# Row passes of a graph network on one core: the one-hot builder reads its constant from SBUF instead of PSUM, and the freed PSUM bank becomes a second psY

## The chip, the cores and the metric

The kernel runs on 1 core of one Trainium2 chip. The metric is the device time of one execution in microseconds. Of the kernel before there are three timed runs: 7092.05, 7099.6 and 7102.12 us, median 7099.6 us.

## The reference, cut to what matters

The kernel computes a layer of a graph network, an LSTM, a second (attention) graph layer and a routed mixture of experts. The change touches the first layer alone: two hypergraph convolutions over 106,250 edges and 6,250 nodes of 256 values. Each convolution is two sums over edges, and each sum (a "row pass" here) gathers one row for each edge and adds it to the row of its destination:

```python
edge_feat = b_inv[:, None] * jax.ops.segment_sum(xw[src], he, num_segments=num_edges)
out = d_inv[:, None] * jax.ops.segment_sum(edge_feat[he], src, num_segments=num_nodes)
return out + b
```

A scaling by the degree, a bias, a PReLU, and, after the second convolution, an addition and a layer norm follow.

## The kernel before, in words

`stage_row_pass` is called four times: s1 and s3 of kind "edge", s2 of kind "mid", s4 of kind "last" (passes one to four). The destinations are sorted, so the edges are cut into 832 tiles of 128, and eight tiles make a group (104 groups). Each engine has its own program, and semaphores order them:

- GpSimd issues one indirect gather for each tile (`indirect_dma_start`, L306): 128 rows of 256 values from the table in HBM to `rows` in SBUF. The row numbers come from `ids`, in SBUF. It runs 832 of them in a row and only waits for a free place in `rows` (32 tiles).
- VectorE builds a one-hot matrix for each group (`one_group`, L451): 128x1024 values, each a comparison of `iota` (0 to 127, broadcast over eight tiles) with `rel` (the destination, relative to the group's first). It works three groups ahead.
- TensorE multiplies the one-hots with the rows and sums in PSUM (`part`, L563); the row that the group shares with the group before comes in with L551 and L571.
- ScalarE copies the sum to SBUF (`raw`, L353), and VectorE finishes the group (`finish`): inverse degree (L408, L410), then scaling (L413, "edge") or scaling and bias (L419) with PReLU (L425, L426) and, in "last", additions (L424, L434) and the norm (L436 to L446). Right behind `finish` of one group it builds the one-hot of the group three further on.
- In "mid", TensorE transposes the result (`turn`, L529, into `psT`) and multiplies it with the next weights (`make`, L536, into `psY`), and ScalarE copies that out (`copy_made`, L335). `psY` is one bank, so `make` waits until the product before was copied.
- SyncE stores the finished rows.

PSUM has eight banks here: four `part`, two `psT`, one `psY` and one, `fixed`, that holds constants: at the start of each pass VectorE copies `iota` into it (L373), and in "mid" and "last" the bias too (L375). L451 reads `iota` from it and L419 the bias; `rel`, `raw` and every output are in SBUF.

The attention stage, later in the same kernel, has the same shape of work: gathers on GpSimd (L1423), a weighting on VectorE with both inputs in SBUF (L1625, 128x1024), and a one-hot (L1631, 128x512) that compares `cst["iota"]` in SBUF with `rel` in SBUF.

Of the kernel before, what the change touches and what calls it, by code (L numbers as in the profile page):

```python
# [13 lines left out]
ALU = mybir.AluOpType  # L14
ACT = mybir.ActivationFunctionType
AX = mybir.AxisListType

P = 128
N = 6250
D = 256  # L20
NB = 49
# [6 lines left out]
JT = 8  # L28
# [169 lines left out]
def stage_row_pass(nc, cst, name, kind, table, to, degrees=None, w=None, bias=None, own=None, acc=None):  # L198
# [11 lines left out]
    OG, LA = 4, 3  # L210
# [4 lines left out]
    with ExitStack() as ctx:  # L215
        m = Mem(nc, ctx)
# [5 lines left out]
        low, inv = m.sb(f"{name}_low", [P, D]), m.sb(f"{name}_inv", [P, 1])  # L222
        window = [m.sb(f"{name}_window{b}", [P, 3, P]) for b in range(2)]
        part = [m.ps(f"{name}_part{b}", [P, 512]) for b in range(4)]
        fixed = m.ps(f"{name}_fixed", [P, 512])
        iota = fixed[:, 0:P]
        if bias is not None:
            bias_row, bias = bias, fixed[:, P:P + D]
        if turns:
            psT = [m.ps(f"{name}_psT{b}", [P, 512]) for b in range(2)]  # L230
        if kind == "mid":
            turned_x = [m.sb(f"{name}_xT{b}", [P, 2, P]) for b in range(2)]
            psY = m.ps(f"{name}_psY", [P, 512])
            y = [m.sb(f"{name}_y{b}", [P, D]) for b in range(2)]
            fill = m.sb(f"{name}_fill", [P, NT * H8])
            by_block = m.sb(f"{name}_by_block", [NB, P])
            deg, total, upto, none = (m.sb(f"{name}_{n}", [P, NB]) for n in ("deg", "total", "upto", "none"))
# [4 lines left out]
            var, std, rstd = (m.sb(f"{name}_{n}", [P, 1]) for n in ("var", "std", "rstd"))  # L242
        rows_in = [m.sem(f"{name}_rows_in{i}") for i in range(RT // G4)]
        summed, group_done, raw_ready = m.sem(f"{name}_summed"), m.sem(f"{name}_group_done"), m.sem(f"{name}_raw_ready")
        held = m.sem(f"{name}_held")
        onehot_ready, cleared = m.sem(f"{name}_onehot_ready"), m.sem(f"{name}_cleared")
        v, inverting, scaled = m.sem(f"{name}_v"), m.sem(f"{name}_inverting"), m.sem(f"{name}_scaled")
        ready, stored = m.sem(f"{name}_ready"), m.sem(f"{name}_stored")
# [61 lines left out]
        @block.scalar  # L310
        def _(act):
            act.sem_inc(raw_ready, 4)
            act.sem_inc(turned_out, 2)
            act.sem_inc(made_out, 2)
            if kind == "mid":
                act.dma_start(by_block[:], degrees[0:NP_, :].rearrange("(b p) o -> b (p o)", p=P)).then_inc(deg_in, 16)
                act.activation(fill[:], cst["ones"][:, 0:1].to_broadcast([P, NT * H8]), ACT.Copy, scale=-BIG
                               ).then_inc(filled, 1)
                act.wait_ge(filled, 1)
                act.dma_start(cst["runs"].rearrange("(p t) h -> p (t h)", p=P), fill[:]).then_inc(fill_stored, 16)  # L320
            def copy_turned(k, b, at):
                act.wait_ge(turned, k + 3)
                if kind == "mid":
                    act.wait_ge(made, k + 1)
                if kind == "last":
                    act.wait_ge(turned_out, k + 2)
                act.sem_inc(issue, 1)
                put = turned_x[b][:] if kind == "mid" else acc[:, 0:2, bass.ds(at, P)]
                act.activation(put, psT[b][:, 0:D].rearrange("p (k n) -> p k n", k=2), ACT.Copy).then_inc(turned_out, 1)  # L329

            def copy_made(k, b):
                act.wait_ge(made, k + 3)
                act.wait_ge(stored, 16 * k + 16)
                act.sem_inc(issue, 1)
                act.activation(y[b][:], psY[:, 0:D], ACT.Copy).then_inc(made_out, 1)  # L335

            def round_of(i, opening):
                first = None
                if kind == "last":
                    first = windows(mybir.EngineType.Activation, 0, 2) if opening else \  # L340
                        windows(mybir.EngineType.Activation, RG * i - 2, RG)
                for u in range(RG):
                    g = RG * i + u
                    if turns and not (opening and u < 2):
                        copy_turned(g - 2, u % 2, first and first[u - 2 if opening else u])
                    if kind == "mid" and not (opening and u < 3):
                        copy_made(g - 3, (u + 1) % 2)
                    act.wait_ge(group_done, g + 1)
                    act.wait_ge(scaled, g + 1)
                    if per_store == 32:  # L350
                        act.wait_ge(stored, per_store * g + per_store)
                    act.sem_inc(issue, 1)
                    act.activation(raw[u][:, 0:D + 1], part[u][:, 0:D + 1], ACT.Copy).then_inc(raw_ready, 1)  # L353
                    if kind == "last":
                        act.wait_ge(std_in, g + 1)
                        act.activation(std[:], var[:], ACT.Sqrt).then_inc(std_ready, 1)

            round_of(0, True)
            with act.Fori(1, ROUNDS) as i:
                round_of(i, False)  # L360
            first = windows(mybir.EngineType.Activation, NJ - 2, 2) if kind == "last" else None
            for g in range(NJ, NJ + 3):
                if turns and g < NJ + 2:
                    copy_turned(g - 2, g % 2, first and first[g - NJ])
                if kind == "mid":
                    copy_made(g - 3, (g + 1) % 2)
            if kind == "mid":
                act.wait_ge(fill_stored, 16)

        @block.vector  # L370
        def _(dve):
            dve.sem_inc(scaled, 4)
            dve.tensor_copy(iota, cst["iota"][:]).then_inc(held, 1)  # L373
            if bias is not None:
                dve.tensor_copy(bias, bias_row[:]).then_inc(held, 1)  # L375
            dve.wait_ge(held, 1 if bias is None else 2)

            def count_starts():
                dve.wait_ge(deg_turned, 1)
                dve.tensor_copy(deg[:], psT[0][:, 0:NB]).then_inc(deg_v, 1)  # L380
                dve.wait_ge(deg_v, 1)
                dve.tensor_scalar(none[:], deg[:], 0.0, float(EP), ALU.is_equal, ALU.mult).then_inc(deg_v, 1)
                dve.wait_ge(deg_turned, 2)
                dve.tensor_copy(total[:], psY[:, 0:NB]).then_inc(deg_v, 1)
                dve.wait_ge(deg_v, 3)
                dve.tensor_tensor_scan(upto[:], cst["ones"][:, 0:NB], total[:], 0.0, ALU.mult, ALU.add
                                       ).then_inc(deg_v, 1)
                dve.wait_ge(deg_v, 4)
                dve.tensor_tensor(upto[:], upto[:], total[:], ALU.subtract).then_inc(deg_v, 1)
                dve.wait_ge(deg_v, 5)  # L390
                dve.tensor_tensor(upto[:], upto[:], none[:], ALU.add).then_inc(deg_v, 1)
                dve.wait_ge(deg_v, 6)
                dve.tensor_tensor(cst["start"][:], upto[:], psT[1][:, 0:NB], ALU.add).then_inc(deg_v, 1)

            def finish(g, u):

                b = u % 2
                at = [0]

                def link(ins):  # L400
                    at[0] += 1
                    ins.then_inc(v, 1)
                    dve.wait_ge(v, NV * g + at[0])
# [12 lines left out]
                    dve.wait_ge(turned, g + 1)  # L416
                if kind == "last":
                    dve.wait_ge(stored, 16 * g + 16)
                link(dve.scalar_tensor_tensor(out=x[b][:], in0=raw[u][:, 0:D], scalar=inv[:, 0:1], in1=bias,  # L419
                                              op0=ALU.mult, op1=ALU.add))  # L420
                dve.sem_inc(scaled, 1)
                if kind == "last":
# [25 lines left out]
                dve.wait_ge(ready, g + 1)  # L448

            def one_group(g, u):  # L450
                dve.tensor_tensor(onehot[:, u % OG], iota.unsqueeze(1).to_broadcast([P, JT, P]),  # L451
                                  cst["rel"][:, 1, bass.ds(JT * g, JT)].unsqueeze(2).to_broadcast([P, JT, P]),
                                  ALU.is_equal).then_inc(onehot_ready, 1)
                dve.tensor_copy(sel[:, u % OG, 0:1], cst["shared"][:, bass.ds(g, 1)]).then_inc(onehot_ready, 1)
# [56 lines left out]
        def _(pe):  # L511
# [4 lines left out]
            def count_starts():  # L516
                pe.wait_ge(deg_in, 16)
                pe.transpose(psT[0][:, 0:NB], by_block[:], cst["ident"][0:NB, 0:NB]).then_inc(deg_turned, 1)
                pe.wait_ge(deg_v, 1)
                pe.matmul(psY[:, 0:NB], cst["ones"][:], deg[:], start=True, stop=True)  # L520
                pe.matmul(psT[1][:, 0:NB], cst["before"][:], deg[:], start=True, stop=True).then_inc(deg_turned, 1)
                pe.wait_ge(deg_v, 7)

            def turn(g, b):
# [6 lines left out]

            def make(g, b):
                pe.wait_ge(turned_out, g + 3)
                pe.wait_ge(made_out, g + 2)
                for k in range(2):
                    ins = pe.matmul(psY[:, 0:D], turned_x[b][:, k, :], w[:, k, :], start=(k == 0), stop=(k == 1))  # L536
                ins.then_inc(made, 1)

            def make_and_turn(g, u, opening=False):
# [1966 lines left out]
```

## Time and profile before

| what | us | share of the span |
|---|---|---|
| profiled execution, its own time | 7099.6 | |
| its span | 7098.0 | 100% |
| TensorE, matmuls busy | 4508.8 | 64% |
| GpSimd busy | 4587.1 | 65% |
| VectorE busy | 2746.4 | 39% |
| ScalarE busy | 959.5 | 14% |

The profiled execution is the median run. The share of GpSimd is the gathers in the main: L306, 3328 instructions, 3173.0 us busy with 953 ns each. The time in which an engine waits is not in these shares, and an engine that isn't the bound of a stage may wait at no cost; so each stage has to be read by itself. In the timeline a row gives the start, the duration and the instruction, and what stands in brackets is how long the engine sat idle before it and who ended that. A time like 5602.37 is from the span's start. In the table of stretches the columns are the stretch and its length, the busy time of TensorE's matmuls, TensorE's weight loads, VectorE, ScalarE and GpSimd (each with its instructions), TensorE's granted clock as a share of full speed, the busy share of the DMA engines, and GB/s. In a row of a group the numbers behind the count are busy us in total, mean ns of one, and idle time ahead of them.

### The profile page before, as it was taken

What the parts mean: (1) busy time and instruction counts of PE and PEld (TensorE: products, weight loads), DVE (VectorE), ACT (ScalarE), POOL (GpSimd) and SP (SyncE); (2) the same over time, 40 slices, a digit from 0 to 9 for tenths busy, and PEclk for the clock granted to TensorE, in tenths of its full rate; (3) what the DMA queues carried; (4) which work ended last, traced back from release to release, by engine and by line L of the source; (5) the groups of instructions that cost most, each with busy time, mean ns of one, the idle gap of its engine ahead of it and who ended that gap; (6) DMA issues with size and microseconds to landing.
All of it is one profiled execution on the core that took longest, in us unless ns stands there. A gap on an engine that the chain in (4) does not pass through costs nothing. (4 is left out here: it accounts for less than half of the span.)

```text
span 7098.0 us, 77997 instructions
## 1 busy us (share of the span) xinstructions
PE 4508.8 (64%) x18874; PEld 3583.0 (50%) x18874; DVE 2746.4 (39%) x7381; ACT 959.5 (14%) x2757; POOL 4587.1 (65%) x4610
## 2 busy tenths in 40 slices
PE   4655555666665665565656565999645666666489
PEld 3444444555554444444444444999433444444377
DVE  3111111222222111112555554222655666666644
ACT  2000000111110000000000001433220000000333
POOL 2777776777776777777777775111237777776545
PEclk8777887888887778777878887999776777777699
DMA  5888887444443444443544443070054444443455
GB/s 141 116 119 119 118 117 122 117 117 116 118 117 106 117 118 118 118 117 115 144 141 143 142 143 114 0 226 0 19 146 125 122 122 122 122 121 107 141 88 88
DMA packets 485563, 820.77 MB, mean 116 GB/s; under 512 B 108459, under 2 KB 344100, under 8 KB 485100
## 3 DMA queue, kind: packets, MB, share of 16 engines
q0 software_dynamic: 223760, 583.20, 36.9%
q1 hardware_dynamic: 261436, 232.51, 10.7%
q10 hardware_dynamic: 200, 3.43, 0.1%
q14 instruction: 135, 1.11, 0.1%
q8 instruction: 32, 0.52, 0.0%
HBM read 649.02 MB, written 170.02 MB: 115 GB/s over the span
## 5 line engine op out<-in xcount | busy, mean ns | idle before, releaser
L306 POOL DMA_INDIRECT s_rows<-table,ids x3328 | 3173.0, 953 | 1112.2 <-issue 982.4
L563 PE MATMUL s_part<-s_rows,s_onehot 128*128 128x257 f32 x6656 | 2212.0, 498 | 1627.3 <-DMA s_rows<-table,ids 1596.0
L563 PEld LDWEIGHTS s_part<-s_rows,s_onehot 128*128 128x128 f32 x6656 | 1640.8, 256 | 2101.8 <-issue 1441.8
L1423 POOL DMA_INDIRECT at_rows<-h_t,ids x832 | 977.8, 1175 | 303.9 <-issue 252.0
L408 DVE TENSOR_SCALAR s_inv<-s_raw 128x1 f32<-128x1 f32 x416 | 64.0, 154 | 2697.9 <-ACT s_raw L353 2697.9
L1804 PE MATMUL at_part<-at_rows,at_onehot 128*128 128x264 f32 x1664 | 583.3, 485 | 4.0 <-DVE at_onehot L1631 4.0
L451 DVE TENSOR_TENSOR s_onehot<-s_fixed,rel 128x1024 f32<-128x1024 f32 x416 | 507.6, 1221 | 64.0 <-DVE s_row L446 28.6
L353 ACT ACTIVATE s_raw<-s_part 128x257 f32<-128x257 f32 x416 | 160.6, 386 | 2351.1 <-PE s_part L563 2041.2
L1039 POOL COPY acc<-h 128x125 f32 x160 | 66.6, 417 | 558.0 <-DVE h L1067 558.0
L1804 PEld LDWEIGHTS at_part<-at_rows,at_onehot 128*128 128x128 f32 x1664 | 366.1, 238 | 69.8 <-issue 4.1
L2230 POOL DMA_INDIRECT out<-ex_y,ex_ids x112 | 179.7, 1604 | 163.8 <-DMA out<-ex_y,ex_ids 99.7
L1625 DVE TENSOR_TENSOR at_rows<-at_rows 128x1024 f32<-128x1024 f32 x208 | 252.5, 1214 | 37.5 <-issue 37.4
L571 PE MATMUL s_part<-s_rows,s_sel 128*128 128x257 f32 x824 | 246.0, 380 | 0.0
L1744 PE MATMUL at_ps_z<-ident,at_zc 128*128 128x128 f32 x52 | 24.5, 471 | 327.0 <-ACT at_zc L1435 327.0
L1744 PEld LDWEIGHTS at_ps_z<-ident,at_zc 128*128 128x128 f32 x52 | 9.5, 182 | 360.9 <-issue 308.7
L984 PE MATMUL sw_ps<-xs,wih 128*128 x1600 | 189.8, 278 | 1.2 <-PEq L940 1.2
L984 PEld LDWEIGHTS sw_ps<-xs,wih 128*128 128x128 f32 x1600 | 185.5, 195 | 1.4 <-issue 1.4
L1905 POOL DMA_INDIRECT xs_d<-ro_f,ro_pos x98 | 96.7, 987 | 117.3 <-DVE ro_pos L2113 88.3
L571 PEld LDWEIGHTS s_part<-s_rows,s_sel 128*128 128x128 f32 x824 | 156.9, 190 | 21.6
L329 ACT ACTIVATE s_xT<-s_psT 128x256 f32<-128x256 f32 x104 | 39.8, 383 | 813.1 <-PE s_psT L529 813.1
L536 PE MATMUL s_psY<-w,s_xT 128*128 128x256 f32 x416 | 148.3, 494 | 1.9 <-ACT s_y L335 1.9
L1631 DVE TENSOR_TENSOR at_onehot<-iota,rel 128x512 f32<-128x512 f32 x208 | 141.2, 679 | 0.0
(357 smaller groups left out, 5637.1 us busy)
## 6 DMA issues: line engine op xcount, KB each, us to landing
s_rows<-table,ids POOLq DMA_INDIRECT x3328, 2.8
xs_d<-blank SPq DMA_DIRECT2D x38, 1032.0 KB, 13.2
table<-s_x SPq DMA_DIRECT2D x208, 128.0 KB, 2.5
ex_x<-xs_d SPq DMA_DIRECT2D x60, 258.0 KB, 3.3
table<-s_y SPq DMA_DIRECT2D x104, 128.0 KB, 2.2
s_at_node<-in_x SPq DMA_DIRECT2D x104, 128.0 KB
s_at_node<-xn_d SPq DMA_DIRECT2D x104, 128.0 KB
x_d<-s_x SPq DMA_DIRECT2D x104, 128.0 KB, 2.5
```

Source lines behind the costliest of these rows:

```text
L306: pool.indirect_dma_start(rows[:, t % RT, 0:D], None, table[0:NP_, :], bass.IndirectOffsetOnAxis(cst["ids"][:, t:t + 1], 0)).then_inc(rows ...
L353: act.activation(raw[u][:, 0:D + 1], part[u][:, 0:D + 1], ACT.Copy).then_inc(raw_ready, 1)
L451: dve.tensor_tensor(onehot[:, u % OG], iota.unsqueeze(1).to_broadcast([P, JT, P]), cst["rel"][:, 1, bass.ds(JT * g, JT)].unsqueeze(2).to_b ...
L536: ins = pe.matmul(psY[:, 0:D], turned_x[b][:, k, :], w[:, k, :], start=(k == 0), stop=(k == 1))
L563: ins = pe.matmul(part[u][:, 0:D + 1], onehot[:, u, t % JT, :], rows[:, t, 0:D + 1], start=False, stop=(t == JT * u + JT - 1))
L571: pe.matmul(part[(u + 1) % 4][:, 0:D + 1], sel[:, (u + 1) % OG, :], rows[:, t, 0:D + 1], start=True, stop=False).then_inc(summed, 1)
L984: pe.matmul(ps[u][half][:, q * C:(q + 1) * C], wih[:, kk, col:col + P], xs[:, kk, bass.ds(step, 1), :].rearrange("p a c -> p (a c)"), star ...
L1423: pool.indirect_dma_start(rows[:, t % AHEAD, :], None, table, bass.IndirectOffsetOnAxis(cst["ids"][:, t:t + 1], 0)).then_inc(rows_in[t % A ...
L1625: dve.tensor_tensor(rv[:, :, 0:D].rearrange("p t (h d) -> p t h d", h=H8), rv[:, :, 0:D].rearrange("p t (h d) -> p t h d", h=H8), rv[:, :, ...
L1631: dve.tensor_tensor(onehot[:, t:t + G4, :], cst["iota"][:].unsqueeze(1).to_broadcast([P, G4, P]), rel[:, bass.ds(TIT * n + t, G4)].unsquee ...
L1804: ins = pe.matmul(part[k][:, 0:W], onehot[:, t, :], row, start=(t % JT == 0), stop=False)
L2230: pool.indirect_dma_start(out, bass.IndirectOffsetOnAxis(ids[u][:, c:c + 1], 0), y[u][:, c, :], None, compute_op=ALU.add).then_inc(added[u ...
```

## The change

`iota` and the bias are no longer copied into PSUM; L451 and L419 read them from SBUF, where they were already. The bank of `fixed` becomes a second `psY`: `make` and `copy_made` alternate between the two, and `make` waits for the product before the last instead of the last (`g + 1` for `g + 2`). In `count_starts`, which runs once, one small product goes to the second `psY` instead of the second `psT`. The semaphore `held` goes with the copies.

```diff
--- before.py
+++ after.py
@@ -222,15 +222,11 @@
         low, inv = m.sb(f"{name}_low", [P, D]), m.sb(f"{name}_inv", [P, 1])
         window = [m.sb(f"{name}_window{b}", [P, 3, P]) for b in range(2)]
         part = [m.ps(f"{name}_part{b}", [P, 512]) for b in range(4)]
-        fixed = m.ps(f"{name}_fixed", [P, 512])
-        iota = fixed[:, 0:P]
-        if bias is not None:
-            bias_row, bias = bias, fixed[:, P:P + D]
         if turns:
             psT = [m.ps(f"{name}_psT{b}", [P, 512]) for b in range(2)]
         if kind == "mid":
             turned_x = [m.sb(f"{name}_xT{b}", [P, 2, P]) for b in range(2)]
-            psY = m.ps(f"{name}_psY", [P, 512])
+            psY = [m.ps(f"{name}_psY{b}", [P, 512]) for b in range(2)]
             y = [m.sb(f"{name}_y{b}", [P, D]) for b in range(2)]
             fill = m.sb(f"{name}_fill", [P, NT * H8])
             by_block = m.sb(f"{name}_by_block", [NB, P])
@@ -242,7 +238,6 @@
             var, std, rstd = (m.sb(f"{name}_{n}", [P, 1]) for n in ("var", "std", "rstd"))
         rows_in = [m.sem(f"{name}_rows_in{i}") for i in range(RT // G4)]
         summed, group_done, raw_ready = m.sem(f"{name}_summed"), m.sem(f"{name}_group_done"), m.sem(f"{name}_raw_ready")
-        held = m.sem(f"{name}_held")
         onehot_ready, cleared = m.sem(f"{name}_onehot_ready"), m.sem(f"{name}_cleared")
         v, inverting, scaled = m.sem(f"{name}_v"), m.sem(f"{name}_inverting"), m.sem(f"{name}_scaled")
         ready, stored = m.sem(f"{name}_ready"), m.sem(f"{name}_stored")
@@ -332,7 +327,7 @@
                 act.wait_ge(made, k + 3)
                 act.wait_ge(stored, 16 * k + 16)
                 act.sem_inc(issue, 1)
-                act.activation(y[b][:], psY[:, 0:D], ACT.Copy).then_inc(made_out, 1)
+                act.activation(y[b][:], psY[b][:, 0:D], ACT.Copy).then_inc(made_out, 1)
 
             def round_of(i, opening):
                 first = None
@@ -370,10 +365,6 @@
         @block.vector
         def _(dve):
             dve.sem_inc(scaled, 4)
-            dve.tensor_copy(iota, cst["iota"][:]).then_inc(held, 1)
-            if bias is not None:
-                dve.tensor_copy(bias, bias_row[:]).then_inc(held, 1)
-            dve.wait_ge(held, 1 if bias is None else 2)
 
             def count_starts():
                 dve.wait_ge(deg_turned, 1)
@@ -381,7 +372,7 @@
                 dve.wait_ge(deg_v, 1)
                 dve.tensor_scalar(none[:], deg[:], 0.0, float(EP), ALU.is_equal, ALU.mult).then_inc(deg_v, 1)
                 dve.wait_ge(deg_turned, 2)
-                dve.tensor_copy(total[:], psY[:, 0:NB]).then_inc(deg_v, 1)
+                dve.tensor_copy(total[:], psY[0][:, 0:NB]).then_inc(deg_v, 1)
                 dve.wait_ge(deg_v, 3)
                 dve.tensor_tensor_scan(upto[:], cst["ones"][:, 0:NB], total[:], 0.0, ALU.mult, ALU.add
                                        ).then_inc(deg_v, 1)
@@ -390,7 +381,7 @@
                 dve.wait_ge(deg_v, 5)
                 dve.tensor_tensor(upto[:], upto[:], none[:], ALU.add).then_inc(deg_v, 1)
                 dve.wait_ge(deg_v, 6)
-                dve.tensor_tensor(cst["start"][:], upto[:], psT[1][:, 0:NB], ALU.add).then_inc(deg_v, 1)
+                dve.tensor_tensor(cst["start"][:], upto[:], psY[1][:, 0:NB], ALU.add).then_inc(deg_v, 1)
 
             def finish(g, u):
 
@@ -416,7 +407,7 @@
                     dve.wait_ge(turned, g + 1)
                 if kind == "last":
                     dve.wait_ge(stored, 16 * g + 16)
-                link(dve.scalar_tensor_tensor(out=x[b][:], in0=raw[u][:, 0:D], scalar=inv[:, 0:1], in1=bias,
+                link(dve.scalar_tensor_tensor(out=x[b][:], in0=raw[u][:, 0:D], scalar=inv[:, 0:1], in1=bias[:],
                                               op0=ALU.mult, op1=ALU.add))
                 dve.sem_inc(scaled, 1)
                 if kind == "last":
@@ -448,7 +439,7 @@
                 dve.wait_ge(ready, g + 1)
 
             def one_group(g, u):
-                dve.tensor_tensor(onehot[:, u % OG], iota.unsqueeze(1).to_broadcast([P, JT, P]),
+                dve.tensor_tensor(onehot[:, u % OG], cst["iota"][:].unsqueeze(1).to_broadcast([P, JT, P]),
                                   cst["rel"][:, 1, bass.ds(JT * g, JT)].unsqueeze(2).to_broadcast([P, JT, P]),
                                   ALU.is_equal).then_inc(onehot_ready, 1)
                 dve.tensor_copy(sel[:, u % OG, 0:1], cst["shared"][:, bass.ds(g, 1)]).then_inc(onehot_ready, 1)
@@ -517,8 +508,8 @@
                 pe.wait_ge(deg_in, 16)
                 pe.transpose(psT[0][:, 0:NB], by_block[:], cst["ident"][0:NB, 0:NB]).then_inc(deg_turned, 1)
                 pe.wait_ge(deg_v, 1)
-                pe.matmul(psY[:, 0:NB], cst["ones"][:], deg[:], start=True, stop=True)
-                pe.matmul(psT[1][:, 0:NB], cst["before"][:], deg[:], start=True, stop=True).then_inc(deg_turned, 1)
+                pe.matmul(psY[0][:, 0:NB], cst["ones"][:], deg[:], start=True, stop=True)
+                pe.matmul(psY[1][:, 0:NB], cst["before"][:], deg[:], start=True, stop=True).then_inc(deg_turned, 1)
                 pe.wait_ge(deg_v, 7)
 
             def turn(g, b):
@@ -531,9 +522,9 @@
 
             def make(g, b):
                 pe.wait_ge(turned_out, g + 3)
-                pe.wait_ge(made_out, g + 2)
+                pe.wait_ge(made_out, g + 1)
                 for k in range(2):
-                    ins = pe.matmul(psY[:, 0:D], turned_x[b][:, k, :], w[:, k, :], start=(k == 0), stop=(k == 1))
+                    ins = pe.matmul(psY[b][:, 0:D], turned_x[b][:, k, :], w[:, k, :], start=(k == 0), stop=(k == 1))
                 ins.then_inc(made, 1)
 
             def make_and_turn(g, u, opening=False):
```

## Rows read from the trace of the kernel before

**Rows 1.** Stretches, gather loops of passes one to four, then attention: length, busy time (x instructions)

```profile
139.70:1181.60 1041.90, 603.41 (x1854) 467.78 (x1855) 199.00 (x516) 39.40 (x102) 788.62 (x832) 0.78 0.86 117
1205.00:2253.10 1048.10, 684.55 (x2463) 540.71 (x2463) 299.10 (x731) 111.71 (x305) 794.82 (x832) 0.83 0.41 120
2274.90:3315.90 1041.00, 617.70 (x1856) 476.95 (x1856) 199.14 (x519) 39.78 (x103) 787.71 (x832) 0.79 0.40 118
3329.10:4384.20 1055.10, 616.19 (x2058) 476.83 (x2058) 528.26 (x1437) 98.67 (x306) 801.83 (x832) 0.82 0.49 142
5302.50:6534.00 1231.50, 728.62 (x2588) 507.63 (x2588) 809.40 (x2176) 112.36 (x456) 977.73 (x832) 0.72 0.45 124
```

**Rows 2.** Waits of GpSimd and TensorE, whole span: total, times, longest

```profile
POOL s_rows L306 <- issue: 982.4, 3224, 0.3
...
PE s_part L563 <- DMA s_rows<-table,ids: 1596.0, 401, 11.8
...
PE s_part L551 <- DMA s_rows<-table,ids: 51.5, 3, 17.7
```

**Rows 3.** Timeline of one group in pass one: start, duration, instruction

```profile
1004.00 0.95 POOL L306 DMA_INDIRECT s_rows<-table,ids  x1 [0.30 <-issue]
...
1004.80 0.35 DVE L413 TENSOR_SCALAR s_x<-s_raw,s_inv 128x256 f32<-128x256 f32 x1
1005.07 1.22 DVE L451 TENSOR_TENSOR s_onehot<-s_fixed,rel 128x1024 f32<-128x1024 f32 x1
1005.25 0.94 POOL L306 DMA_INDIRECT s_rows<-table,ids  x1 [0.30 <-issue]
```

**Rows 4.** Timeline in the attention stage, a first place

```profile
5601.11 0.95 POOL L1423 DMA_INDIRECT at_rows<-h_t,ids  x1 [0.30 <-issue]
...
5601.60 1.20 DVE L1625 TENSOR_TENSOR at_rows<-at_rows 128x1024 f32<-128x1024 f32 x1
...
5602.37 1.87 POOL L1423 DMA_INDIRECT at_rows<-h_t,ids  x1 [0.30 <-issue]
...
5602.73 0.67 DVE L1631 TENSOR_TENSOR at_onehot<-iota,rel 128x512 f32<-128x512 f32 x1
```

**Rows 5.** Timeline in the attention stage, a second place

```profile
5605.62 1.22 DVE L1625 TENSOR_TENSOR at_rows<-at_rows 128x1024 f32<-128x1024 f32 x1
5605.80 1.86 POOL L1423 DMA_INDIRECT at_rows<-h_t,ids  x1 [0.30 <-issue]
...
5606.76 0.68 DVE L1631 TENSOR_TENSOR at_onehot<-iota,rel 128x512 f32<-128x512 f32 x1
```

**Rows 6.** Timeline in pass two, two places: a short operation just ahead of a gather

```profile
1475.22 0.48 DVE L426 SCALAR_TENSOR_TENSOR s_x<-s_x,s_low 128x256 f32<-128x256 f32 x1
1475.25 0.95 POOL L306 DMA_INDIRECT s_rows<-table,ids  x1 [0.30 <-issue]
...
2171.25 0.43 DVE L426 SCALAR_TENSOR_TENSOR s_x<-s_x,s_low 128x256 f32<-128x256 f32 x1
2171.30 1.19 POOL L306 DMA_INDIRECT s_rows<-table,ids  x1 [0.30 <-issue]
```

**Rows 7.** Groups of VectorE instructions in the attention stage

```profile
L1625 DVE TENSOR_TENSOR at_rows<-at_rows 128x1024 f32<-128x1024 f32 x200 | 242.8, 1214 | 37.5 <-issue 37.4
L1631 DVE TENSOR_TENSOR at_onehot<-iota,rel 128x512 f32<-128x512 f32 x200 | 135.8, 679 | 0.0
```

**Rows 8.** Groups of VectorE instructions in pass two

```profile
L451 DVE TENSOR_TENSOR s_onehot<-s_fixed,rel 128x1024 f32<-128x1024 f32 x104 | 127.3, 1225 | 25.7 <-DVE s_x L426 25.5
L419 DVE SCALAR_TENSOR_TENSOR s_x<-s_raw,s_inv,s_fixed 128x256 f32<-128x256 f32 x104 | 50.0, 481 | 8.0
L426 DVE SCALAR_TENSOR_TENSOR s_x<-s_x,s_low 128x256 f32<-128x256 f32 x104 | 44.6, 429 | 3.6
```

**Rows 9.** TensorE with psY in pass two; the copy of iota, one line

```profile
L536 PE MATMUL s_psY<-w,s_xT 128*128 128x256 f32 x416 | 148.3, 494 | 1.9 <-ACT s_y L335 1.9
...
L373 DVE COPY s_fixed<-iota x4: 295/295/295, 138.8 to 3328.3; 128x128 f32<-128x128 f32 x4
```

## The prediction, made before the change was run

> **What bounds the kernel now.** The first thing to read is the table of stretches [rows 1]. In each of the four row passes GpSimd issues 832 gathers in 1041.0 to 1055.1 us, which is 1.25 us a gather: 0.95 us in the instruction and 0.30 us to the next. The second is the list of waits [rows 2]: the gathers wait for nothing but those 0.3 us (3224 times, 982.4 us, put down to issue), never for a place in the buffer, while TensorE waits 1596.0 us for gathered rows. So GpSimd's instruction stream sets the length of the passes, from the first gather to the last, and TensorE (603 to 685 us busy of some 1045) and VectorE (199 to 528 us) have room. Whatever lengthens a gather is paid in full; whatever shortens TensorE's or VectorE's work is paid nothing. Four passes times 104 groups of eight gathers make 416 groups of 10.0 us.
>
> The third thing to read is how long a gather takes, by what VectorE does beside it. In pass one the one-hot builder runs 1.22 us, with `iota` in PSUM and `rel` in SBUF, and the gather that starts 0.18 us into it takes 0.94 us, as if it weren't there [rows 3]. The attention stage issues as many gathers, 832, but GpSimd is busy 977.73 us with them instead of 788 [rows 1]. There L1625 and L1631 have both inputs in SBUF. A gather that starts 0.18 us behind the start of L1625 takes 1.86 us and ends at 5607.66, that is 0.82 us behind the end of L1625 (5606.84) [rows 5]. One that starts within L1625 at 5602.37 takes 1.87 us and ends at 5604.24, 0.84 us behind the end of L1631 (5603.40) [rows 4]: here the second operation, which began 0.07 us before the first ended, kept it out as well. L1631 is the form that L451 gets by this change: `iota` broadcast from SBUF against `rel` in SBUF. The gather at 5601.11, with L1625 starting 0.49 us after it, took its 0.95 us. So the gather needs something early, after some 0.95 - 0.82 = 0.13 us; if a VectorE operation with two inputs in SBUF has it by then, the gather stands until that one ends and goes on for 0.82 us. How far ahead VectorE must be is seen in pass two: an operation started 0.05 us ahead of the gather holds it (1.19 us), one 0.03 us ahead doesn't (0.95 us) [rows 6].
>
> **The one-hot, L451.** Its own duration should stay: 1225 ns now with one input in PSUM [rows 8], 1214 ns for as many elements with both in SBUF [rows 7]. What it does to GpSimd is new. Of a 1.22 us operation, 0.05 us at the front and 0.13 us at the end don't count, so a gather that starts in a window of 1.04 us is held, by 0 to 1.04 us, evenly. Gathers start every 1.25 us, so an operation catches at most one, and with phases evenly spread the mean is 1.04 x 1.04 / (2 x 1.25) = 0.43 us. Times 416: 180 us. Bounds: 0 if every one-hot fell where it catches nothing, 416 x 1.04 = 433 us if each held a gather for its whole window. A second way to the price needs no phases: attention's gathers cost 977.73 - 788 = 190 us more, for 242.8 + 135.8 = 378.6 us of L1625 and L1631 [rows 7], 0.50 us a microsecond; L451 is busy 416 x 1.22 = 508 us, which gives 254 us. Spread over all 809 us of VectorE's work there it is 0.23 a microsecond, or 119 us. I take the 180 us, since it rests on the same durations and spacing as the passes have; attention's pairs run back to back and hold longer.
>
> The delay isn't absorbed: behind the held gather stand all later gathers in GpSimd's queue, then their landing, TensorE's sums, ScalarE's copy, VectorE's `finish` and SyncE's store. VectorE builds the one-hot three groups ahead and has long idled, so it isn't late itself.
>
> The Trainium skill speaks of this in "SBUF — State Buffer", section "Who interferes with whom": an operation with two SBUF inputs contends with GpSimd's reads, but it infers that descriptor generation needs the write side, and that a `tensor_tensor` therefore doesn't stall a DMA issued from GpSimd. By that inference the sum here would be 0; by the rows above it is 180 us, and the trace disagrees with the inference (1.86 us against 0.95 us), while it agrees with the contention.
>
> **The bias in L419 (passes two and four).** 208 times, 481 ns now; the neighbour L426, of the same kind with both inputs in SBUF, takes 429 ns [rows 8]. So VectorE saves 208 x 0.05 = 11 us, beside GpSimd's stream, worth nothing (if that cover were gone, 11 us). It now can hold a gather too: window 0.43 - 0.18 = 0.25 us, 0.25 x 0.25 / 2.5 = 0.025 us, times 208 makes 5 us; bounds 0 and 208 x 0.25 = 52 us. I take 5.
>
> **The removed copies.** Four of `iota` at 0.295 us [rows 9], two of the bias with twice the elements, at most 0.59 us: 2.4 us at most. They stand ahead of the first one-hots, while TensorE waits for the first gathers to land (51.5 us in three passes [rows 2]): 0, and 2.4 us if that cover were gone. At the start of a pass three or four one-hots run in a row; each is counted above.
>
> **The second psY.** TensorE waits 1.9 us in all for ScalarE's copy of `psY` ahead of `make` [rows 9], because the products come 10 us apart. That is the most the second bank can give, and it lies in TensorE's slack or the last groups of pass two: 0. The small product moved in `count_starts` runs once, 0.
>
> **Sum.** 180 + 5 + 0 + 0 = 185 us. The profiled execution took 7099.6 us, which is also the median of the three runs; 7099.6 + 185 = 7284.6, so 7285 us, 2.6% slower. Its own range: phases somewhat uneven on the low side (two thirds of 180 us, 7225 us), the price by attention's ratio on the high side (254 + 5, 7359 us).
>
> **Rivals.**
> - Held through the pair. In passes one and three L451 starts 0.08 us before L413 ends [rows 3], and L413 too may hold a gather. Whether a waiting gather gets in between two such operations goes both ways: at 5602.37 it didn't, at 5605.80 it did, with L1631 starting 0.08 us before the end of L1625 [rows 4, 5]. That overlap is that of L413 and L451, so I expect it to get in. If not, the pair holds for 0.35 + 1.22 - 0.08 = 1.49 us, less 0.18 is 1.31, less half a spacing is 0.68 us, 0.25 more in 208 groups: 52 us. The first one-hots of a pass would hold one gather up to 4 x 1.2 us in place of four times 0.43, some 3 us in each pass, 12 in all. 7285 + 64 = 7349 us.
> - Locked phases. A group is finished at a set distance behind its last gather, so all one-hots of a pass may fall at the same phase. For it: that distance is the sum of the same steps each time. Against: TensorE's clock changes from 0.78 to 0.83 of full speed between passes and within them [rows 1], which shifts the distance. Locked at the dear end up to 7099.6 + 433 + 5 = 7538 us; at the cheap end down to 7105 us.
> - The gathers aren't held, 7100 us, no change: the other side of my forecast. It would need the hold in attention to come from L1625 alone, or from what the gather there carries, and to be absent with `iota` as the broadcast operand. Against it stands 5602.37, where the end of L1631 set the gather's end [rows 4]. It decides if fewer than 14 us of the 185 arise, that is under 0.034 us a one-hot. The inference of the skill leads to the same.
> - Faster. Second bank and copies in full: 1.9 + 2.4 = 4.3 us, 7095 us, within 0.2% still; to be faster by more something must shorten the gathers themselves, for which no row speaks.
>
> **How the numbers follow.** 0.2% (14 us) is about what a measurement of this kernel can tell from no change. Chances: the forecast 0.68, held through the pair 0.14, locked phases 0.08, not held 0.07, faster 0.03. The three first are slower, 0.90 (a lock so cheap that it stays within 14 us is worth less than 0.01); same 0.07; faster 0.03. The range runs from 7225 to 7385 us: below it lie not held, faster and the cheap locks, above it the dear locks and the pair together with the ratio of attention.
>
> **What would show it.** In the profile after, L306 should have a mean of about 953 + 185 / 3328 = 1009 ns (3358 us busy in all), a median still near 0.95 us and a maximum near 2 us. About eight in ten one-hots should have a held gather that ends 0.82 us behind the end of L451. L451 stays at 1.21 to 1.23 us, L419 falls to 0.43 us, and the idle time between gathers stays at 0.30 us; the attention stage doesn't move. Pass one and three should grow by 45 us, two and four by 48. The prediction is wrong if gathers keep 0.95 us beside L451, or if their sum grows and the span doesn't.

## The result and the profile after

The changed kernel takes 7258.4 us (median of 4 runs, 7251.83 to 7262.59), the kernel before, on the same chip, 7095.8 us: a ratio of 1.0228, 95% interval 1.021 to 1.0246. That is 163 us slower. The span of the profiled execution grew from 7098.0 to 7255.1 us.

The stretches of the changed kernel, the gather loops of passes one to four and attention, with the columns of [rows 1]:

```profile
137.90:1227.50 1089.60, 599.01 (x1856) 464.68 (x1856) 200.05 (x519) 39.87 (x103) 836.39 (x832) 0.77 0.82 112
1251.80:2341.50 1089.70, 687.64 (x2463) 543.63 (x2463) 301.16 (x732) 111.76 (x305) 836.52 (x832) 0.82 0.40 115
2361.80:3451.00 1089.20, 606.14 (x1856) 468.77 (x1856) 199.74 (x518) 39.88 (x103) 836.03 (x832) 0.78 0.39 112
3464.50:4546.00 1081.50, 619.27 (x2058) 479.39 (x2058) 535.16 (x1444) 99.07 (x306) 828.28 (x832) 0.81 0.48 138
5461.30:6693.00 1231.70, 728.66 (x2588) 505.56 (x2588) 811.88 (x2176) 112.52 (x456) 978.47 (x832) 0.72 0.45 124
```

GpSimd's busy time (the column ahead of the last three) rose by 47.8, 41.7, 48.3 and 26.5 us, 164.3 in all, and the stretches by 47.7, 41.6, 48.2 and 26.4 us. So what the gathers gained in length is the whole loss. TensorE, VectorE and ScalarE are busy nearly as before, and attention stayed (977.73 and 978.47 us). Two groups of the page of the changed kernel, the gathers and the one-hot:

```profile
L301 POOL DMA_INDIRECT s_rows<-table,ids x3328 | 3337.3, 1003 | 1111.3 <-issue 967.9
L442 DVE TENSOR_TENSOR s_onehot<-iota,rel 128x1024 f32<-128x1024 f32 x416 | 510.5, 1228 | 63.6 <-DVE s_row L437 28.6
```

The mean of a gather went from 953 to 1003 ns. That isn't an even lengthening, as the gather's own row shows (its durations are minimum, median and maximum):

```profile
L301 POOL DMA_INDIRECT s_rows<-table,ids x3328: 944/947/2006, 137.9 to 4545.1; - x196
```

The timeline of the changed kernel in pass one, where [rows 3] had a gather that nothing touched:

```profile
300.19 0.95 POOL L301 DMA_INDIRECT s_rows<-table,ids  x1 [0.30 <-issue]
...
301.10 0.35 DVE L404 TENSOR_SCALAR s_x<-s_raw,s_inv 128x256 f32<-128x256 f32 x1
301.37 1.22 DVE L442 TENSOR_TENSOR s_onehot<-iota,rel 128x1024 f32<-128x1024 f32 x1
301.44 1.96 POOL L301 DMA_INDIRECT s_rows<-table,ids  x1 [0.30 <-issue]
```

The one-hot ends at 302.59 us, the gather at 303.40 us, 0.81 us later. I followed each gather over 965 ns to the VectorE instruction that ended some 0.82 us before it: one-hots held 327 gathers, for 46.8, 38.1, 47.4 and 27.6 us in the four passes, 159.9 us in all; the bias addition held 44 gathers, for 4.8 us in pass two and 1.7 us in pass four. ("Held" means here: the gather took longer than the 0.95 us of one that nothing touched.)

### The profile page after: what moved, and what is told of

Same layout as the page of the kernel before. It is cut to its first block and busy times, and to the rows that moved or that the text cites. A ratio compares the mean times of both kernels' runs of the same rounds, so it can differ in the third digit from the quotient of the medians.

```text
span 7255.1 us, 78015 instructions
## 1 busy us (share of the span) xinstructions
PE 4491.0 (62%) x18874; PEld 3567.0 (49%) x18874; DVE 2751.6 (38%) x7375; ACT 961.2 (13%) x2757; POOL 4754.5 (66%) x4610
## 5 line engine op out<-in xcount | busy, mean ns | idle before, releaser
L301 POOL DMA_INDIRECT s_rows<-table,ids x3328 | 3337.3, 1003 | 1111.3 <-issue 967.9
L442 DVE TENSOR_TENSOR s_onehot<-iota,rel 128x1024 f32<-128x1024 f32 x416 | 510.5, 1228 | 63.6 <-DVE s_row L437 28.6
```

Of the source, the lines that this page charges most:

```text
L301: pool.indirect_dma_start(rows[:, t % RT, 0:D], None, table[0:NP_, :], bass.IndirectOffsetOnAxis(cst["ids"][:, t:t + 1], 0)).then_inc(rows ...
L442: dve.tensor_tensor(onehot[:, u % OG], cst["iota"][:].unsqueeze(1).to_broadcast([P, JT, P]), cst["rel"][:, 1, bass.ds(JT * g, JT)].unsquee ...
```

## The experiments

Ratios are to the kernel before, run on the same chip, with their 95% intervals.

**One edit at a time.** First `iota` alone from SBUF, then the bias alone, everything else as before:

```diff
-dve.tensor_tensor(onehot[:, u % OG], iota.unsqueeze(1).to_broadcast([P, JT, P]),
+dve.tensor_tensor(onehot[:, u % OG], cst["iota"][:].unsqueeze(1).to_broadcast([P, JT, P]),
```

> The kernel before with one edit: L451 reads iota from SBUF; the bias stays in PSUM, the copies and the one psY stay. My theory (the one-hot with two SBUF inputs holds the gather that starts within it): nearly all of the change's loss is here. The changed kernel's gathers are busy 3337.3 us against 3173.0 before; L451 alone should bring them to some 3330 us and the time to 1.020 to 1.023 of before. Rival 1 (the bias or the second psY costs a good part): 1.010 to 1.018. Rival 2 (the removed copies had hidden a gain): more than 1.024.

Measured 7264.3 us, 1.0234 (1.0217 to 1.0251). The gathers are busy 3340.7 us. Both are a little above what was expected. The one-hot's operand carries the whole loss within the noise: 1.0234 and 1.0228 can't be told apart, and a gain of a few us hidden in the removed copies isn't excluded by this interval.

```diff
-link(dve.scalar_tensor_tensor(out=x[b][:], in0=raw[u][:, 0:D], scalar=inv[:, 0:1], in1=bias,
+link(dve.scalar_tensor_tensor(out=x[b][:], in0=raw[u][:, 0:D], scalar=inv[:, 0:1], in1=bias_row[:],
```

> The kernel before with the other edit alone: L419 reads the bias from SBUF in passes two and four, 208 times; iota stays in PSUM. My theory: a window of 0.25 us catches a gather seldom and shortly; 5 us, ratio 1.000 to 1.0015, the gathers' busy time from 3173.0 to some 3178 us. Rival: any operation with two SBUF inputs holds the gather beside it for its whole length, 208 x 0.25 = 52 us, ratio 1.007.

Measured 7100.9 us, 1.0006 (0.9996 to 1.0016); gathers busy 3175.9 us, 3 us more. So the rival of 52 us falls; between 0 and 5 us the times don't decide.

**The second psY.** The changed kernel with one bank (the small product of `count_starts` goes back to `psT`):

```diff
-psY = [m.ps(f"{name}_psY{b}", [P, 512]) for b in range(2)]
+psY = [m.ps(f"{name}_psY", [P, 512])] * 2
...
-pe.wait_ge(made_out, g + 1)
+pe.wait_ge(made_out, g + 2)
```

> The changed kernel with one psY bank, and the waits as before. Theory: the second bank is worth nothing, 1.022 to 1.025 of before, the same as the changed kernel. Rival: the second bank gives pass two something back, so that without it the time is over 1.026.

Measured 7262.7 us, 1.0228 (1.0211 to 1.0246), the ratio of the changed kernel itself. The second bank is worth nothing here.

**How the hold grows with the length of an operation.** The same one-hot in pieces, both inputs in SBUF (here two; the other run has four of two tiles each):

```diff
-dve.tensor_tensor(onehot[:, u % OG], cst["iota"][:].unsqueeze(1).to_broadcast([P, JT, P]),
-                  cst["rel"][:, 1, bass.ds(JT * g, JT)].unsqueeze(2).to_broadcast([P, JT, P]),
-                  ALU.is_equal).then_inc(onehot_ready, 1)
+for c in range(0, JT, 4):
+    ins = dve.tensor_tensor(onehot[:, u % OG, c:c + 4], cst["iota"][:].unsqueeze(1).to_broadcast([P, 4, P]),
+                            cst["rel"][:, 1, bass.ds(JT * g + c, 4)].unsqueeze(2).to_broadcast([P, 4, P]),
+                            ALU.is_equal)
+ins.then_inc(onehot_ready, 1)
```

> The changed kernel with its one-hot built in two operations of 512 elements in place of one of 1024, both inputs in SBUF. My theory: the hold goes by the square of what is left of an operation after 0.18 us, and a gather gets in between two back-to-back operations. Two windows of 0.50 us: 2 x 0.5 x 0.5 / 2.5 = 0.20 us a group in place of 0.43, so the one-hots' cost falls from some 160 to some 75 us and the time to 1.010 to 1.013 of before. Rival 1 (in proportion to VectorE's time with two SBUF inputs, which grows from 1.22 to 1.36 us a group): 1.025. Rival 2 (no gather gets in between two back-to-back operations, so the pair holds for 1.28 us): 1.023 to 1.026.

> The changed kernel with its one-hot built in four operations of 256 elements, some 0.43 us each. My theory: four windows of 0.25 us, 4 x 0.25 x 0.25 / 2.5 = 0.10 us a group, some 40 us in all, ratio 1.005 to 1.008. Rival 1 (in proportion to time, 1.72 us a group): 1.031. Rival 2 (the four hold as one block of 1.47 us): 1.035 to 1.042.

Measured: two pieces 7185.6 us, 1.0127 (1.011 to 1.0144); four pieces 7132.1 us, 1.0044 (1.0027 to 1.0061). VectorE works longer (540.0 and 596.3 us with the one-hots in place of 510.5) and the kernel gets faster, so the cost isn't in proportion to VectorE's time, and back-to-back pieces don't hold as one. The one-hots' share of the holds is 73.7 us with two pieces and 32.5 us with four, against 83 and 42 us by the square of what is left of each piece behind its first 0.18 us (0.50 and 0.25 us). Four pieces thus came out below the expected 1.005 to 1.008. The square is an average over phases and fits only in the sum: with two pieces the passes cost 26.1, 12.6, 25.8 and 9.1 us, where it gives 20.8 us for each. The timeline with two pieces, in pass three (the row with x2 is both pieces, 0.68 us each):

```profile
2418.01 1.28 DVE L443 TENSOR_TENSOR s_onehot<-iota,rel 128x512 f32<-128x512 f32 x2
2418.13 1.38 POOL L301 DMA_INDIRECT s_rows<-table,ids  x1 [0.30 <-issue]
```

The gather ends at 2419.51 us, 0.82 us behind the end of the first piece (2418.69), while the second ran on to 2419.29: it got in between. So did all 157 gathers of that run that a first piece held.

**Reads or writes.** The kernel before, with one operation more in passes one and three, two inputs in SBUF and its result in PSUM:

```diff
+if kind == "edge":
+    dve.wait_ge(spared, g + 1)
+    dve.tensor_tensor(spare[:], cst["iota"][:].unsqueeze(1).to_broadcast([P, JT, P]),
+                      cst["rel"][:, 1, bass.ds(JT * g, JT)].unsqueeze(2).to_broadcast([P, JT, P]),
+                      ALU.is_equal).then_inc(spared, 1)
```

> The kernel before, with an operation more on VectorE behind each one-hot of passes one and three (208 in all): the same comparison once more, but with both inputs in SBUF and its result to a spare PSUM tile that nobody reads. L451 itself keeps iota in PSUM. It tells whether the gather is held by what VectorE reads or by where it writes. If by the two reads from SBUF: the gathers of passes one and three are held as in the changed kernel, each of these passes some 40 to 50 us longer, ratio 1.011 to 1.014. If a write to SBUF were needed (the inference that a gather's descriptors want the write side): no gather longer, ratio 0.999 to 1.001, since VectorE has room for 1.2 us more a group.

Measured 7185.3 us, 1.0119 (1.0102 to 1.0136). Its stretches of passes one and two, with GpSimd's busy time, the clock, the DMA share and GB/s:

```profile
140.20:1233.20 1093.00, 839.71 (x832) 0.77 0.80 112
1256.00:2304.30 1048.30, 795.01 (x832) 0.83 0.41 120
```

Pass one, with the spare operation, costs 51 us more in GpSimd than before; pass two, without, is as it was (794.82 and 795.01). The spare operation writes nothing to SBUF. L451 of the kernel before, with one SBUF input and its output in SBUF, holds nothing: 365 gathers started within it, and their median is 0.946 us, the longest 0.98 us. So for this comparison it is the second read from SBUF that holds a gather, and no write to SBUF is needed.

For other operations a second input isn't needed. L413 (a scaling by one value for each partition) has one tensor as input and goes from SBUF to SBUF; in pass one of the kernel before it held 12 gathers, for 0.8 us in all:

```profile
400.22 0.35 DVE L413 TENSOR_SCALAR s_x<-s_raw,s_inv 128x256 f32<-128x256 f32 x1
400.33 1.07 POOL L306 DMA_INDIRECT s_rows<-table,ids  x1 [0.30 <-issue]
400.49 1.22 DVE L451 TENSOR_TENSOR s_onehot<-s_fixed,rel 128x1024 f32<-128x1024 f32 x1
```

The gather ends at 401.40 us, 0.83 us behind the end of L413 (400.57), and L451, which ran on, didn't touch it. No run takes this operation's input or output out of SBUF alone, so which of its accesses holds the gather stays open.

**Why pass four lost less.** Its one-hots cost 27.6 us where 0.43 us each make 45. Two runs take away what could set the phase, both on the changed kernel. In the first the intermediate x of pass four lies in a PSUM tile `xp`; L410 writes it and L415 to L417 and L425 read it there:

```diff
+t = xp[:, 0:D] if kind == "last" else x[b][:]
...
-link(dve.tensor_tensor(x[b][:], x[b][:], at_node[b][:, 1, :], ALU.add))
+link(dve.tensor_tensor(t, t, at_node[b][:, 1, :], ALU.add))
```

> The changed kernel, with the intermediate x of pass four in a PSUM tile, so that L415, L417 and L425 of the changed kernel (the additions and the PReLU) have one SBUF input each and hold no gather; the one-hot still holds. In the changed kernel pass four lost only 26 us in place of some 48. Theory (locked phase): a gather held by L417 starts the next ones at a set distance, so that the one-hot 2.6 us later meets them at a cheap place; without that hold the one-hots of pass four cost 38 to 47 us as in the other passes, and GpSimd's gathers of pass four stay at 825 to 836 us busy (828.3 in the changed kernel). Rival (the cheap phase comes from the length of the steps alone): the one-hots go on costing 28 us and the other holds (12 us) vanish, 814 to 819 us. Time: 1.022 to 1.025 by the first, 1.020 to 1.021 by the second.

Measured 7256.7 us, 1.022 (1.0203 to 1.0237); pass four's gathers busy 824.46 us, of which one-hots hold 33.2. The one-hots' cost is neither 28 nor 38 to 47 us. Pass three, which this edit doesn't touch, went from 47.4 to 52.3 us in the same run, so 5.6 us more may be chance: the holds of L417 were a small part of the cause at most. In the changed kernel 30 of the one-hots of pass four held nothing because a gather had started less than 0.03 us behind them, too early to be held, and the next one came over 1.2 us behind them (in one group there was only the latter); here it is still 25.

In the second run the last scaling of the norm, L437, reads from PSUM as well:

```diff
+link(dve.tensor_tensor(xp[:, D:2 * D], t, at_node[b][:, 0, :], ALU.add))
...
-dve.tensor_scalar(row[b][:], x[b][:], mv[:, 0:1], rstd[:, 0:1], ALU.subtract, ALU.mult
+dve.tensor_scalar(row[b][:], xp[:, D:2 * D], mv[:, 0:1], rstd[:, 0:1], ALU.subtract, ALU.mult
```

> The changed kernel with the intermediates of pass four in PSUM as in the run before that, and besides a second copy of x in PSUM (one operation of 256 elements more a group) from which the last scaling of the norm (L446 of the kernel before, a tensor_scalar with SBUF in and out) reads. In the changed kernel that operation takes 0.41 us in most groups and over 0.45 us in 31, and in 27 of these 31 the next gather starts over 1.2 us behind the one-hot, where nothing is held. Theory: a gather holds this operation back and so puts the one-hot just behind a gather's start, at the cheap phase; read from PSUM it is not held back, the phases spread and the one-hots of pass four cost 38 to 46 us in place of 27.6 (33.2 with the intermediates alone in PSUM); pass four's gathers are busy 828 to 836 us. Rival (the cheap phase comes from the fixed length of the steps): the gathers starting over 1.2 us behind stay at 20 to 30 of 104, and the one-hots' cost at 28 to 34 us. Time: 1.022 to 1.026 by either, so the profile decides.

Measured 7267.1 us, 1.0235 (1.0219 to 1.0252). The stretch of pass four, first of the run with x in PSUM, then of this one:

```profile
3470.60:4548.30 1077.70, 824.46 (x832) 0.80 0.48 139
```

```profile
3470.20:4566.00 1095.80, 842.58 (x832) 0.79 0.47 137
```

The one-hots hold for 52.8 us now, spread over all phases, and only 6 are in the free place. That is more than the expected 38 to 46 us, as the gathers' 842.58 us are more than 828 to 836: the cheap phase is gone, but its size without it was forecast too low. The run changes more than the one read: the added operation (0.43 us) and the scaling, longer when it reads from PSUM (mean 543 ns in place of 467), move the phase too, and the run doesn't part these. The timeline of the changed kernel in pass four shows what the scaling does there:

```profile
3734.37 0.95 POOL L301 DMA_INDIRECT s_rows<-table,ids  x1 [0.30 <-issue]
...
3734.86 0.58 DVE L437 TENSOR_SCALAR s_row<-s_x,s_mv,s_rstd 128x256 f32<-128x256 f32 x1
3735.60 1.28 DVE L442 TENSOR_TENSOR s_onehot<-iota,rel 128x1024 f32<-128x1024 f32 x1 [0.16 <-DVE s_row L437]
3735.62 0.95 POOL L301 DMA_INDIRECT s_rows<-table,ids  x1 [0.30 <-issue]
```

L437 takes 0.58 us beside the gather in place of 0.41, and the one-hot starts 0.16 us behind its end, 1.23 us behind that gather's start and 0.02 us ahead of the next, which is too late to hold it. This is so in 27 of the 30 groups: L437 took 0.57 to 0.66 us, and whether it had started 0.41 or 0.50 us behind the gather, it ended 1.07 us behind the gather's start, so that every one of these one-hots began 0.02 to 0.03 us ahead of the next gather. The held-back scaling thus puts them all at one phase; these rows, more than the run, show it.

**The same cure elsewhere.** Attention has both kinds of two-input operations in the kernel before. Here its constant, its weights and the intermediates of a finished group go to one PSUM bank:

```diff
+dve.tensor_copy(wt, rv[:, :, D:W]).then_inc(put, 1)
+dve.wait_ge(put, TIT // G4 * n + t // G4 + 1)
...
-                  rv[:, :, D:W].unsqueeze(3).to_broadcast([P, G4, H8, D // H8]),
+                  wt.unsqueeze(3).to_broadcast([P, G4, H8, D // H8]),
...
-dve.tensor_tensor(onehot[:, t:t + G4, :], cst["iota"][:].unsqueeze(1).to_broadcast([P, G4, P]),
+dve.tensor_tensor(onehot[:, t:t + G4, :], iota.unsqueeze(1).to_broadcast([P, G4, P]),
```

> The kernel before with the attention stage treated as the row passes were: iota copied once to PSUM and read from there by L1631, the weights of L1625 copied to PSUM ahead of it (a small copy more for each of 208 operations), and the finishing of a group (L1654 to L1664) with its intermediates in PSUM, so that none of these has two SBUF inputs. The row passes are untouched. Theory: of the 190 us that the gathers of attention cost more than those of a row pass, what L1625, L1631, L1660 and L1664 hold goes, 150 to 180 us; ratio 0.975 to 0.980, the gathers' mean from 1175 to some 960 to 990 ns. Rival 1 (the gathers of attention are longer because their rows are 264 wide or their table lies elsewhere): ratio 0.998 to 1.002. Rival 2 (VectorE, with the copies on top, becomes the bound): 0.985 to 1.01.

Measured 6948.4 us, 0.9782 (0.9766 to 0.9798). The gathers of attention, and its weighting, in that run:

```profile
L1427 POOL DMA_INDIRECT at_rows<-h_t,ids x832 | 811.3, 975 | 304.6 <-issue 245.3
...
L1634 DVE TENSOR_TENSOR at_rows<-at_rows,at_held 128x1024 f32<-128x1024 f32 x208 | 254.1, 1222 | 22.3
```

A gather takes 975 ns in place of 1175; 166 us of the 190 are gone, for 208 small copies more on VectorE. What else lengthened these gathers, the width of their rows for one, is at most the remaining 24 us.

> The kernel before, with the attention stage as in the run that put its constants and intermediates in PSUM (0.978 of before), and besides the intermediates of pass four in PSUM. Pass four's gathers are held for some 14 us in the kernel before; theory: that goes too, 0.9755 to 0.9775. Rival: VectorE's steps in pass four, longer by the PSUM accesses, or new phases give it back: 0.978 to 0.980.

It is the edit above together with the PSUM intermediate of pass four (`xp`, as in the run on pass four, but on the kernel before). Measured 6930.2 us, 0.9768 (0.9754 to 0.9781). Pass four's gathers are busy 788.3 us in place of 801.8. Its median lies 18 us below that of the attention edit alone, but on another chip, where the kernel before was 6 us faster as well; as ratios the two intervals overlap, so the times don't show the second gain. The gathers' busy time does.

## Why the prediction came out as it did

- **GpSimd's stream is the bound, and a longer gather is paid in full.** Shown: 164.3 us more busy time, stretches longer by as much, a span longer by 157.1 us (the rest of the kernel gave some 7 us back, for which no run looks). The idle time between gathers stayed at 0.30 us.
- **The one-hot holds a gather by its second read from SBUF.** Shown by the edit alone (1.0234) and by the spare operation that writes to PSUM (1.0119). The rival, no hold with `iota` as the broadcast operand, fell. So did the inference in the Trainium skill, "SBUF — State Buffer", section "Who interferes with whom", that a `tensor_tensor` leaves a DMA issued from GpSimd alone: 51 us in one pass stand against it. Its rule that an operation with two SBUF inputs contends with GpSimd's reads agrees.
- **The size, 180 us for the one-hots.** Measured 159.9 us, which makes the 163 us of the result in place of the forecast 185. The term was too large in one place: "with phases evenly spread the mean is 0.43 us". In passes one to three the mean was 0.42 us (132.3 us by 312), near what was worked out, though as an average of 0.45, 0.37 and 0.46 us; in pass four it was 0.27 us, mainly because a held-back L437 puts over a quarter of the one-hots (27 of 104) just ahead of a gather. So the mechanism was right and the even spread was not a property of this kernel: how near the three passes came was partly luck. With one psY the same operations cost 45.3, 35.8, 52.4 and 25.0 us. That is the rival of locked phases, in one pass and at its cheap end, which I had priced at the dear end in the main.
- **Held through the pair.** Fell for the row passes: with two pieces the gather gets in between them (1.0127 where one block would give 1.023 or more), and in pass one of the changed kernel 11 gathers that started within L404 ended 0.82 us behind it while L442 ran on. It isn't false in general. In attention of the kernel before, of 176 gathers held by L1625 84 stayed out until L1631 had ended too, all where L1631 started 0.069 to 0.071 us before the end of L1625; the 92 others, with 0.079 to 0.085 us, got in between. The prediction had one gather of each kind and judged by this overlap, which was right.
- **The bias, 5 us.** 6.5 us held in the changed kernel, 1.8 us in the run with that edit alone; the size isn't settled. One statement missed: the bias addition was to fall from 0.48 to 0.43 us like its neighbour L426, and takes 0.487 us in pass four. (L426 takes a constant where L419 takes `inv`, a value for each partition; no run shows whether that is why.) Lying beside GpSimd's stream this cost nothing.
- **The first one-hots of a pass.** "Each is counted" counted too much: of the four in pass one, the first held a gather (1.48 us), and the next two gathers started within 0.02 us of the start of a one-hot and weren't held (0.95 us each).
- **Copies and second bank, 0.** Shown for the bank (1.0228 without it); the copies weren't tried alone.
- **The signs.** Forecast: mean of a gather 1009 ns, median as before, maximum near 2 us, eight in ten one-hots with a held gather. Found: 1003 ns, 947 ns, 2.006 us, 327 of 416. The growth of the passes, forecast at 45 us for one and three and 48 us for two and four, missed in pass four (26.4 us) and was 6 us short in pass two (41.6 us).

## What to carry to other kernels

Where GpSimd issues gathers without a pause, look at how many inputs of each VectorE operation beside them lie in SBUF, not at how busy VectorE is: moving one of two inputs to PSUM, at the same duration, was worth 163 us here in the row passes and some 150 us in attention. An operation with one tensor as input, from SBUF to SBUF, can hold a gather as well, as L413 shows, if briefly. If there is no bank, cut a long operation in pieces: four operations of 256 elements cost a fifth of what one of 1024 did, though VectorE worked 17% longer. And a price that depends on the phase of two periodic streams should be given with both ends, for neighbours in a chain can set that phase.

## What the runs showed of the hardware that I had not expected

- The hold goes both ways. The norm's last scaling, with input and output in SBUF and no second tensor, takes 0.41 us alone and 0.58 us where a gather had started 0.49 us before it.
- A held gather gets in between two VectorE operations although the second starts 0.08 us before the first has ended; with 0.07 us it does not (attention, 84 gathers against 92, without an exception).
- Of one-hots that follow each other every 1.2 us, at the start of pass one, only the first held a gather: behind it the gathers, 1.25 us apart, started within 0.02 us of the starts of the next ones and took 0.95 us.
